# Moving the adapter's a-side, its product with x and the first state into the time in which W2 is prepared

## The chip, the cores and the metric

The kernel runs on one core of a Trainium2 chip. The metric is the time of one execution on the device in microseconds (us). Three runs of the kernel before gave 734.57, 734.01 and 733.67 us; the median is 734.01.

## The reference

Two layers with residuals, on x of shape (2, 1024, 256) and a condition of shape (2, 256):

```python
ae    = layernorm(cond) * ln_g + ln_b
h     = gelu(ae @ w1 + b1)                       # exact gelu, 256 wide
xw    = h @ w2 + b2                              # w2: 256 x 4096
a, b  = split(xw); each reshaped to (2, 256, 8)  # rank 8
layer = base_layer + einsum('bdr,bkr->bdk', a, b)
y     = 2 * x + x @ layer                        # the layer's own residual, and the outer one
h_t   = tanh(h_{t-1} @ Wh + y_t @ Wx + bias), 1024 steps, h_0 = cond
out   = y + h_t
```

All is float32. The recurrence is sequential: step t needs step t-1.

## The kernel before, in words

Products run in fp16. A float32 matrix is split into a rounded part ("high", made by ScalarE) and the rest ("low", made by VectorE as matrix minus high), and both parts are multiplied. Channels lie on the 128 partitions, in NM = 2 halves; the two batches NB = 2 lie in the columns. Time is cut into 32 blocks of 32 steps, each of two halves A and B of 16 steps. Every engine has one program written out in order; the engines meet through semaphores. There is no planner: the order in the code is the order on each engine.

The change lies in the part ahead of the first tanh, in which the adapter's weights are made. In order, as the lines of the kernel before number it:

- The condition is normalised, multiplied with w1 (line 468) and goes through the gelu (line 641, ScalarE). `hid_s` holds the result in two parts (line 854).
- W2 (4 MB) is loaded in eight pieces (q, k): q is a quarter of the 4096 columns (quarters 0 and 1 are a, 2 and 3 are b), k a half of its rows. For each piece ScalarE makes the high part (`w2_high`, line 634), VectorE the low part (`w2_low`, line 844), and TensorE multiplies eight times with each (line 483), summing onto a PSUM bank, `acc[0]`, that had been zeroed by a matmul (line 459) and seeded with b2 by VectorE (line 850). The last piece is prepared in two halves (7a, 7b). Piece 0 is prepared ahead of the gelu.
- Within this loop, ahead of piece 2, TensorE turns the first block of x (`turn_x`, line 309), and behind piece 3 ScalarE and VectorE split it into `x_s` (lines 654, 655, 865).
- Behind the loop ScalarE rounds base (line 657), gives the initial state h_0 in all forms that the recurrence reads (lines 574 to 584: `h_pre` twice, `p_f`, `h_rnd`, `h_f`), copies base into the bank where the layer will be summed (line 665), and rounds Wh and Wx (line 646).
- VectorE behind the loop makes base's low part (line 868), the state's low part (`chain_step(A, 0)`, line 744), then waits for all sums of W2 (`s_abcol`) and turns them into coefficients: two reductions (line 873), and for each side, b first, a rounded copy (line 880) and a rest (line 881), into `ab_st`. Then it makes the low parts of Wx and Wh (line 858), and between them splits x a (lines 886, 888).
- TensorE behind the loop multiplies x with base (line 503), turns b's coefficients (`turn_ab(1, 0)`, line 492), makes x a (line 514), turns a's (`turn_ab(0, 1)`), and adds (x a) b to the product with base (line 527) as soon as ScalarE has copied the turned b (line 671). That gives y of the first block (line 796, VectorE). Bias, state and y products (lines 339, 353, 342) fill the bank from which the first tanh reads, and VectorE copies seeds out of it (line 739).
- The first tanh is line 594 (its instruction is recorded at line 574). From there on 1023 further steps follow one another.

Three PSUM banks matter: `acc[0]` takes the sums of W2; `acc[1]` takes b2 turned and later x a; `p_f` takes the high-precision state that `chain_step` reads.

Of the kernel before, what the change touches and what calls it, by code (L numbers as in the profile page):

```python
# [34 lines left out]
P = 128  # L35
# [14 lines left out]
def cond_recurrence(nc, x, cond, base, w1, b1, w2, b2, ln_g, ln_b, wx, wh, b, out):  # L50
    ctx = ExitStack()
    with ctx:
# [238 lines left out]
        def _(pe):  # L291
# [161 lines left out]
            for k in range(NM):  # L453
# [5 lines left out]
            nc.tensor.matmul(acc[0][:, 64:64 + P], ident16[:, :], zeros[:, 0:P],  # L459
                             start=True, stop=True, skip_group_check=True).then_inc(s_b2turn, 1)  # L460
# [12 lines left out]
            pe.wait_ge(s_hid, 1)  # L473
            pe.wait_ge(s_b2seed, 1)
            for n, (q, k) in enumerate(W2_PIECES):
                if n == 2:
                    turn_x()
                for pw, ready in ((0, s_w2hi), (1, s_w2lo)):
                    pe.wait_ge(ready, n + 1 if n < len(W2_PIECES) - 1 else len(W2_PARTS))
                    for r in range(RANK):  # L480
                        c = 64 + (q * RANK + r) * 2 * NB
                        w = w2_s[:, pw, k, columns(q)].rearrange("p (d r) -> p r d", r=RANK)
                        last = nc.tensor.matmul(acc[0][:, c:c + 2 * NB], w[:, r, :],
                                                hid_s[:, k].rearrange("p s b -> p (s b)"),
                                                start=False, stop=True, skip_group_check=True)
            last.then_inc(s_abcol, 1)

            def turn_ab(side, bank):
# [6 lines left out]
                done.then_inc(s_abt, 1)  # L495

# [10 lines left out]
            pe.wait_ge(s_abst, 1)  # L507
            turn_ab(1, 0)
            pe.wait_ge(s_abst, 2)
            for bb in range(NB):  # L510
                rows = slice(bb * 4 * RANK, (bb + 1) * 4 * RANK)
                for ki in range(NM):
                    for px in range(2):
                        xa = nc.tensor.matmul(acc[1][rows, bb * BLOCK:(bb + 1) * BLOCK],
                                              ab_st[:, ki, bb].rearrange("p s r -> p (s r)"), x_s[:, px, ki, bb, :],
                                              start=ki + px == 0, stop=True, skip_group_check=True)
            xa.then_inc(s_xa, 1)
            turn_ab(0, 1)
            pe.sem_clear(s_xsplit)

            pe.wait_ge(s_abts, 1)
            pe.wait_ge(s_xahi, 1)
            for px in range(2):
# [416 lines left out]
```

## Time and profile before

| | us |
|---|---|
| median of 3 runs | 734.01 (733.67 to 734.57) |
| the profiled execution | 734.21 |
| its span in the profile | 732.4 |
| TensorE busy | 668.8 (91%) |
| ScalarE busy | 499.6 (68%) |
| VectorE busy | 282.1 (39%) |

The span is the time from the first to the last instruction that the hardware profiler records. Times inside the profile count from the start of the span. Busy shares are means over the whole span; the part that the change touches is the first 3% of it, and has shares of its own. PE is TensorE (PEld its weight loads), DVE VectorE, ACT ScalarE, SP the engine that issues most transfers. In a row, "idle before <- releaser" is the pause of that engine ahead of the instruction and the work that ended it. Where several instructions are merged in a row, its duration runs from the start of the first to the end of the last.

### The profile page before, as it was taken

Reading aid. Unit: us, or ns where it says so; the run is one execution under the profiler, and the core shown is the slowest. Engines: PE = TensorE matmul, PEld = TensorE weight load, DVE = VectorE, ACT = ScalarE, POOL = GpSimd, SP = SyncE. Lnnn points to the kernel's source line nnn. Section 1 sums busy time; section 2 is a strip of 40 time slices with the busy share of each in tenths; the row PEclk is TensorE's granted clock in tenths of the full one; section 3 lists DMA queues with packets and bytes.
Section 4 is the critical chain, followed back from the end, with each engine's and each line's share of the span. In section 5 each row is a group of like instructions: output and inputs, shape, how many; then the busy total and the mean of one; then the engine's idle time right before and its main releaser. Section 6 shows DMA issues by size and latency. Waiting matters only on the chain.

```text
span 732.4 us, 45930 instructions
## 1 busy us (share of the span) xinstructions
PE 668.8 (91%) x18809; PEld 631.8 (86%) x18809; DVE 282.1 (39%) x1548; ACT 499.6 (68%) x5151; POOL 6.2 (1%) x18
## 2 busy tenths in 40 slices
PE   6999999999999999999999999999999999999997
PEld 5888888888888888898888888888888888888886
DVE  6633333333333333333333333333343333333332
ACT  6766666666666666666666666666666666666665
POOL 3000000000000000000000000000000000000000
DMA  8000000000000000000000000000000000000000
GB/s 294 9 11 8 9 11 12 9 12 8 9 12 11 9 12 8 9 11 11 10 11 7 9 12 10 11 11 6 10 12 9 11 11 5 12 11 9 8 8 5
DMA packets 12261, 12.35 MB, mean 17 GB/s; under 512 B 1802, under 2 KB 11029, under 8 KB 12057
## 3 DMA queue, kind: packets, MB, share of 16 engines
q1 hardware_dynamic: 11979, 9.46, 4.3%
q8 instruction: 148, 2.42, 1.4%
q14 instruction: 56, 0.46, 0.2%
q0 software_dynamic: 64, 0.00, 0.0%
q10 hardware_dynamic: 14, 0.00, 0.0%
HBM read 7.36 MB, written 2.10 MB: 13 GB/s over the span
## 4 chain that ended last, share of the span: by engine, by line
PE 77%; ACT 16%; issue 5%; DVE 1%; DMA 1%; SPq 0%
PE acc L369 31%; PE acc L300 18%; ACT h_pre L574 15%; PE pre L369 8%; PE pre L300 6%; PE p_w L326 4%; PE pre L342 4%; PE p_w L314 3%; PE p_w L309 1%; DVE w_s L844 1%; PE pre L339 1%; DMA w_f<-w_dram 1%; PE p_w L468 0%; ACT lay_s L588 0%; PE p_w L503 0%
## 5 line engine op out<-in xcount | busy, mean ns | idle before, releaser
L574 ACT ACTIVATE h_pre<-pre 128x2 f16<-128x2 f32 x2046 | 240.7, 170 | 222.7 <-PE pre L369 220.7
L369 PEld LDWEIGHTS acc<-h_pre,wh_s 128*128 128x128 f16 x7161 | 275.6, 105 | 76.5 <-issue 60.3
L369 PE MATMUL acc<-h_pre,wh_s 128*128 128x2 f16 x7161 | 335.6, 166 | 0.0
L296 PEld LDWEIGHTS <-wh_s 128*128 128x128 f16 x3068 | 324.4, 106 | 12.1 <-DVE acc L739 0.4
L744 DVE TENSOR_TENSOR h_lo<-p_f,h_pre 128x4 f16<-128x4 f32 x1024 | 165.5, 162 | 436.6 <-ACT p_f L580 432.6
L369 PE MATMUL pre<-h_rnd,wh_s 128*128 128x2 f16 x3066 | 225.4, 166 | 0.0
L369 PE MATMUL acc<-h_lo,wh_s 128*128 128x2 f16 x3069 | 223.8, 165 | 0.0
L300 PE MATMUL acc<-h_pre,wh_s 128*128 128x2 f16 x1023 | 171.0, 167 | 54.7
L584 ACT ACTIVATE h_f<-acc 128x4 f32<-128x4 f32 x1023 | 186.3, 182 | 0.4 <-PE acc L369 0.4
L582 ACT ACTIVATE h_rnd<-acc 128x4 f16<-128x4 f32 x1021 | 172.5, 169 | 0.0
L300 PE MATMUL acc<-h_lo,wh_s 128*128 128x2 f16 x1023 | 167.2, 163 | 0.0
L300 PE MATMUL pre<-h_rnd,wh_s 128*128 128x2 f16 x1022 | 166.9, 163 | 0.0
L369 PEld LDWEIGHTS pre<-h_rnd,wh_s 128*128 128x128 f16 x3066 | 161.6, 105 | 0.0
L580 ACT ACTIVATE p_f<-acc 128x4 f32<-128x4 f32 x1022 | 161.5, 158 | 0.0
L369 PEld LDWEIGHTS acc<-h_lo,wh_s 128*128 128x128 f16 x3069 | 160.0, 104 | 0.1
L342 PE MATMUL pre<-y_s,wx_s 128*128 128x32 f16 x1024 | 59.8, 188 | 0.0
L326 PE MATMUL p_w<-x_s,lay_s 128*128 128x32 f16 x992 | 52.0, 188 | 0.0
L342 PEld LDWEIGHTS pre<-y_s,wx_s 128*128 128x128 f16 x1024 | 44.2, 105 | 0.1
L326 PEld LDWEIGHTS p_w<-x_s,lay_s 128*128 128x128 f16 x992 | 38.5, 104 | 0.0
L314 PE MATMUL p_w<-ident,o_sum 128*64 128x128 f32 x63 | 26.3, 418 | 0.0
L739 DVE COPY acc<-pre 128x32 f32<-128x32 f32 x128 | 25.3, 199 | 0.2 <-PE pre L353 0.2
L339 PE MATMUL pre<-ones,b_w 128*128 128x32 f16 x128 | 24.4, 192 | 0.0
(124 smaller groups left out, 213.8 us busy)
## 6 DMA issues: line engine op xcount, KB each, us to landing
w_f<-w_dram SPq DMA_DIRECT2D x8, 512.0 KB, 8.1
x_in<-x_dram SPq DMA_DIRECT2D x32, 64.0 KB, 2.3
out_dram<-o_row SPq DMA_DIRECT2D x63, 32.0 KB, 1.9
w_f<-w_dram SPq DMA_DIRECT2D x1, 256.0 KB, 4.9
base_f<-base_dram SPq DMA_DIRECT2D x1, 256.0 KB, 10.4
wh_f<-wh_dram SPq DMA_DIRECT2D x1, 256.0 KB, 10.6
wx_f<-wx_dram SPq DMA_DIRECT2D x1, 256.0 KB, 10.5
out_dram<-o_row SPq DMA_DIRECT2D x1, 30.0 KB, 2.2
```

The lines of the kernel that those rows point to most:

```text
L296: nc.tensor.ldweights(w, tile_position=(0, 0))
L300: return nc.tensor.add_instruction(mybir.InstMatmult(name=nc.get_next_instruction_name(), engine=pe.engine, start_tensor_calc=False, stop_ ...
L314: nc.tensor.transpose(p_w[0:HALF * COLS, 0:P], o_sum[:, :], ident[:, :]).then_inc(s_oturn, 1)
L326: last = nc.tensor.matmul(py[:, mo, bb, :], lay_s[:, pw, bb, ki, mo * P:(mo + 1) * P], x_s[:, px, ki, bb, :], start=(bb, mo, ki, pw, px) = ...
L339: last = nc.tensor.matmul(dst, b_w[:, out_channels], ones[:, :], start=True, stop=True, skip_group_check=True)
L342: last = nc.tensor.matmul(dst, wx_s[:, pw, ki, out_channels], y_s[:, py, t, ki, :], start=False, stop=True, skip_group_check=True)
L369: return nc.tensor.matmul(dst, wh_s[:, pw, ki, mo * P:(mo + 1) * P], h[:, par, ki, :], start=False, stop=True, skip_group_check=True)
L574: nc.scalar.activation(h_pre[:, n % 2, m, :], src, func, scale=scale).then_inc(s_hpre[(n // HALF) % 2], 1)
L580: nc.scalar.activation(p_f[:, 0:COLS], src, func, scale=scale).then_inc(s_hf[half], 1)
L582: nc.scalar.activation(h_rnd[:, n % 2].rearrange("p m b -> p (m b)"), src, func, scale=scale).then_inc(s_hrnd[half], 1)
L584: nc.scalar.activation(h_f[:, (n - 1) % BLOCK, :], src, func, scale=scale).then_inc(s_hkeep[half], 1)
L744: nc.vector.tensor_sub(h_lo[:, par].rearrange("p m b -> p (m b)"), p_f[:, 0:COLS], h_pre[:, par].rearrange("p m b -> p (m b)")).then_inc(s ...
```

## The change

- TensorE zeroes 64 columns in each of two banks, `acc[0]` and `p_f`, in place of 128 columns in `acc[0]`. Quarters 0 and 1 of W2 (a) sum onto `acc[0]`, quarters 2 and 3 (b) onto `p_f`. The seeds of b2 are four copies in place of two.
- ScalarE gives the initial state right behind the gelu, ahead of W2's piece 1, waiting for the seeds first; VectorE takes the state's low part ahead of its piece 1. TensorE waits for that before it writes W2's sums into `p_f`.
- VectorE makes a's coefficients (`coefficients(0)`) behind its piece 4, and the split of x a (`split_xa`) behind its piece 5.
- TensorE, ahead of piece 6, makes x a and turns a's coefficients (`first_side`). ScalarE copies the turned a (`keep_ab(0)`) behind its last piece of W2.
- Behind the loop VectorE makes b's coefficients alone; TensorE turns b's alone, and the products of line 527 wait for both copies and for both parts of x a at once.

```diff
@@ -456,8 +456,10 @@
...

             pe.wait_ge(s_ae, 1)
-            nc.tensor.matmul(acc[0][:, 64:64 + P], ident16[:, :], zeros[:, 0:P],
-                             start=True, stop=True, skip_group_check=True).then_inc(s_b2turn, 1)
+            for bank in (acc[0], p_f):
+                zeroed = nc.tensor.matmul(bank[:, 64:64 + P // 2], ident16[:, :], zeros[:, 0:P // 2],
+                                          start=True, stop=True, skip_group_check=True)
+            zeroed.then_inc(s_b2turn, 1)
             for k in range(NM):
                 marked = nc.tensor.matmul(pre[B][:, 1, k * D:(k + 1) * D], ident16[:, :], zeros, start=k == 0,
...
@@ -470,21 +472,6 @@
...


-            pe.wait_ge(s_hid, 1)
-            pe.wait_ge(s_b2seed, 1)
-            for n, (q, k) in enumerate(W2_PIECES):
-                if n == 2:
-                    turn_x()
-                for pw, ready in ((0, s_w2hi), (1, s_w2lo)):
-                    pe.wait_ge(ready, n + 1 if n < len(W2_PIECES) - 1 else len(W2_PARTS))
-                    for r in range(RANK):
-                        c = 64 + (q * RANK + r) * 2 * NB
-                        w = w2_s[:, pw, k, columns(q)].rearrange("p (d r) -> p r d", r=RANK)
-                        last = nc.tensor.matmul(acc[0][:, c:c + 2 * NB], w[:, r, :],
-                                                hid_s[:, k].rearrange("p s b -> p (s b)"),
-                                                start=False, stop=True, skip_group_check=True)
-            last.then_inc(s_abcol, 1)
-
             def turn_ab(side, bank):

...
@@ -493,6 +480,40 @@
...
                                             start=k == 0, stop=True, skip_group_check=True)
                 done.then_inc(s_abt, 1)
+
+            def first_side():
+
+                pe.wait_ge(s_xsplit, 1)
+                pe.wait_ge(s_abst, 1)
+                for bb in range(NB):
+                    rows = slice(bb * 4 * RANK, (bb + 1) * 4 * RANK)
+                    for ki in range(NM):
+                        for px in range(2):
+                            xa = nc.tensor.matmul(acc[1][rows, bb * BLOCK:(bb + 1) * BLOCK],
+                                                  ab_st[:, ki, bb].rearrange("p s r -> p (s r)"), x_s[:, px, ki, bb, :],
+                                                  start=ki + px == 0, stop=True, skip_group_check=True)
+                xa.then_inc(s_xa, 1)
+                turn_ab(0, 1)
+
+            pe.wait_ge(s_hid, 1)
+            pe.wait_ge(s_b2seed, 1)
+            for n, (q, k) in enumerate(W2_PIECES):
+                if n == 2:
+                    turn_x()
+                if n == 4:
+                    last.then_inc(s_abcol, 1)
+                    pe.wait_ge(s_hlo[A], 1)
+                if n == 6:
+                    first_side()
+                for pw, ready in ((0, s_w2hi), (1, s_w2lo)):
+                    pe.wait_ge(ready, n + 1 if n < len(W2_PIECES) - 1 else len(W2_PARTS))
+                    for r in range(RANK):
+                        c = 64 + (q % 2 * RANK + r) * 2 * NB
+                        w = w2_s[:, pw, k, columns(q)].rearrange("p (d r) -> p r d", r=RANK)
+                        last = nc.tensor.matmul((acc[0], p_f)[q // 2][:, c:c + 2 * NB], w[:, r, :],
+                                                hid_s[:, k].rearrange("p s b -> p (s b)"),
+                                                start=False, stop=True, skip_group_check=True)
+            last.then_inc(s_abcol, 1)

             py = p_w[:, P:2 * P].rearrange("p (m c) -> p m c", m=NM)
...
@@ -504,25 +525,13 @@
...
                                          start=mo + ki + pw + px == 0, stop=True, skip_group_check=True)

-            pe.wait_ge(s_abst, 1)
+            pe.wait_ge(s_abst, 2)
             turn_ab(1, 0)
-            pe.wait_ge(s_abst, 2)
-            for bb in range(NB):
-                rows = slice(bb * 4 * RANK, (bb + 1) * 4 * RANK)
-                for ki in range(NM):
-                    for px in range(2):
-                        xa = nc.tensor.matmul(acc[1][rows, bb * BLOCK:(bb + 1) * BLOCK],
-                                              ab_st[:, ki, bb].rearrange("p s r -> p (s r)"), x_s[:, px, ki, bb, :],
-                                              start=ki + px == 0, stop=True, skip_group_check=True)
-            xa.then_inc(s_xa, 1)
-            turn_ab(0, 1)
             pe.sem_clear(s_xsplit)

-            pe.wait_ge(s_abts, 1)
-            pe.wait_ge(s_xahi, 1)
+            pe.wait_ge(s_xas, 1)
+            pe.wait_ge(s_abts, 2)
             for px in range(2):
-                if px == 1:
-                    pe.wait_ge(s_xas, 1)
                 for mo in range(NM):
                     product = nc.tensor.matmul(py[:, mo, :], ab_t[:, 2 + mo, :],
...
@@ -533,7 +542,6 @@
...
                                  stop=True, skip_group_check=True)

-            pe.wait_ge(s_abts, 2)
             pe.wait_ge(s_bw, 16)
             input_products(A, [product for product in INPUT if product[1] is None])
...
@@ -640,12 +648,22 @@
...
                     last = nc.scalar.activation(dst, p_w[:, 256 + m * NB:256 + (m + 1) * NB], ACT.Gelu, bias=vec_c[:, 2, m:m + 1])
             last.then_inc(s_hidhi, 1)
+            act.wait_ge(s_condc, 1)
+            for m in range(NM):
+                give_pre(0, m, cond_c[:, m * NB:(m + 1) * NB], ACT.Copy, 1.0)
+            act.wait_ge(s_b2seed, 1)
+            give_h(0, cond_c[:, :], ACT.Copy, 1.0)

             def high(dst, src, s):
...
                                      src[:, :, :].rearrange("p k n -> p (k n)"), ACT.Copy,
                                      scale=SCALE).then_inc(s_hi, 1)
+
+            def keep_ab(side):
+                act.wait_ge(s_abt, side + 1)
+                nc.scalar.copy(ab_t[:, 2 * side:2 * side + 2, :].rearrange("p q d -> p (q d)"),
+                               pre[A][0:NB * 4 * RANK, 1 - side, 0:NM * P]).then_inc(s_abts, 1)

             for n in range(1, len(W2_PARTS)):
...
@@ -653,23 +671,17 @@
...
                     nc.scalar.copy(cols(x_f[:, :, :, :]), p_w[:, 0:P]).then_inc(s_xfree, 1)
                     nc.scalar.copy(x_s[:, 0], p_w[:, 0:P].rearrange("p (t m b) -> p m b t", m=NM, b=NB)).then_inc(s_xhi0, 1)
+            keep_ab(0)
             act.wait_ge(s_base, 16)
             nc.scalar.copy(base_s[:, 0].rearrange("p k n -> p (k n)"),
                            base_f[:, :, :].rearrange("p k n -> p (k n)")).then_inc(s_basehi, 1)
-            act.wait_ge(s_condc, 1)
-            for m in range(NM):
-                give_pre(0, m, cond_c[:, m * NB:(m + 1) * NB], ACT.Copy, 1.0)
-            give_h(0, cond_c[:, :], ACT.Copy, 1.0)
             act.wait_ge(s_mark, 1)
             for bb in range(NB):
...
             high(wh_s, wh_f, s_wh)
             high(wx_s, wx_f, s_wx)
-            for n, side in enumerate((1, 0)):
-                act.wait_ge(s_abt, n + 1)
-                nc.scalar.copy(ab_t[:, 2 * side:2 * side + 2, :].rearrange("p q d -> p (q d)"),
-                               pre[A][0:NB * 4 * RANK, n, 0:NM * P]).then_inc(s_abts, 1)
+            keep_ab(1)
             first_step()
             layer_high(0, 0)
...
@@ -844,10 +856,12 @@
...

             dve.wait_ge(s_b2turn, 1)
-            pab = acc[0][:, 64:64 + 4 * RANK * 2 * NB].rearrange("p (c s b) -> p s b c", s=2, b=NB)
+            pab = [bank[:, 64:64 + 2 * RANK * 2 * NB].rearrange("p (c s b) -> p s b c", s=2, b=NB) for bank in (acc[0], p_f)]
             b2_c = acc[1][:, 64:64 + 4 * RANK].rearrange("p (r q) -> p q r", q=4)
-            for bb in range(NB):
-                seeded = nc.vector.tensor_copy(pab[:, 1, bb].rearrange("p (q r) -> p q r", r=RANK), b2_c)
+            for side in range(2):
+                for bb in range(NB):
+                    seeded = nc.vector.tensor_copy(pab[side][:, 1, bb].rearrange("p (q r) -> p q r", r=RANK),
+                                                   b2_c[:, 2 * side:2 * side + 2])
             seeded.then_inc(s_b2seed, 1)
             w2_low(0)
...
@@ -858,34 +872,43 @@
...
                                                ALU.mult, ALU.subtract).then_inc(s_split, 1)

+            def coefficients(side):
+                dve.wait_ge(s_abcol, side + 1)
+                q = slice(2 * side, 2 * side + 2)
+                for bb in range(NB):
+                    last = nc.vector.tensor_reduce(ab_f[:, q, bb, :],
+                                                   pab[side][:, :, bb].rearrange("p s (q r) -> p q r s", r=RANK),
+                                                   mybir.AxisListType.X, ALU.add)
+                linked(last)
+                hi, lo = ((slice(0, 2), slice(2, 4)), (slice(0, 4, 2), slice(1, 4, 2)))[side]
+                st = ab_st[:, q].rearrange("p q b s r -> p (q b) s r")
+                full = ab_f[:, q].rearrange("p q b r -> p (q b) r").unsqueeze(2).broadcast_to([P, 2 * NB, 2, RANK])
+                linked(nc.vector.tensor_copy(st[:, :, hi, :], full))
+                nc.vector.tensor_sub(st[:, :, lo, :], full, st[:, :, hi, :]).then_inc(s_abst, 1)
+
+            def split_xa():
+                dve.wait_ge(s_xa, 1)
+                xa = acc[1][0:NB * 4 * RANK, 0:NB * BLOCK].rearrange("p (b t) -> p b t", b=NB)
+                nc.vector.tensor_copy(xa_s[:, 0], xa).then_inc(s_xahi, 1)
+                dve.wait_ge(s_xahi, 1)
+                nc.vector.tensor_sub(xa_s[:, 1], xa, xa_s[:, 0]).then_inc(s_xas, 1)
+
+            chain_step(A, 0)
             for n in range(1, len(W2_PARTS)):
                 w2_low(n)
...
                     dve.wait_ge(s_xhi0, 1)
                     nc.vector.tensor_sub(x_s[:, 1], px, x_s[:, 0]).then_inc(s_xsplit, 1)
+                if n == 4:
+                    coefficients(0)
+                if n == 5:
+                    split_xa()

             dve.wait_ge(s_basehi, 1)
             nc.vector.tensor_sub(base_s[:, 1].rearrange("p k n -> p (k n)"), base_f[:, :, :].rearrange("p k n -> p (k n)"),
                                  base_s[:, 0].rearrange("p k n -> p (k n)")).then_inc(s_baselo, 1)
-            chain_step(A, 0)
-            dve.wait_ge(s_abcol, 1)
-            for bb in range(NB):
-                last = nc.vector.tensor_reduce(ab_f[:, :, bb, :], pab[:, :, bb].rearrange("p s (q r) -> p q r s", r=RANK),
-                                               mybir.AxisListType.X, ALU.add)
-            linked(last)
-            for side, hi, lo in ((1, slice(0, 4, 2), slice(1, 4, 2)), (0, slice(0, 2), slice(2, 4))):
-                q = slice(2 * side, 2 * side + 2)
-                st = ab_st[:, q].rearrange("p q b s r -> p (q b) s r")
-                full = ab_f[:, q].rearrange("p q b r -> p (q b) r").unsqueeze(2).broadcast_to([P, 2 * NB, 2, RANK])
-                linked(nc.vector.tensor_copy(st[:, :, hi, :], full))
-                nc.vector.tensor_sub(st[:, :, lo, :], full, st[:, :, hi, :]).then_inc(s_abst, 1)
+            coefficients(1)
             low(wx_s, wx_f, 0, 2)
-
-            dve.wait_ge(s_xa, 1)
-            xa = acc[1][0:NB * 4 * RANK, 0:NB * BLOCK].rearrange("p (b t) -> p b t", b=NB)
-            nc.vector.tensor_copy(xa_s[:, 0], xa).then_inc(s_xahi, 1)
-            dve.wait_ge(s_xahi, 1)
-            nc.vector.tensor_sub(xa_s[:, 1], xa, xa_s[:, 0]).then_inc(s_xas, 1)
             low(wx_s, wx_f, 1, 2)
             low(wh_s, wh_f, 0, 1)
             dve.wait_ge(s_ymm, 1)
```

## Rows read from the trace of the kernel before

**Rows 1.** The chain of waits, first 40 us: start, length in us, work.
```profile
10.72 3.67 DVE w_s L844 x3
...
14.59 4.71 DVE w_s L844 x5
19.35 0.65 PE acc L483 x8
...
21.40 0.23 PE acc L514 x8
21.64 0.35 PE pre L492 x2
22.06 0.44 PE p_w L527 x4
...
24.33 0.24 ACT h_pre L574 x2
```

**Rows 2.** Busy time of each engine by stretches; PEclk is the granted clock.
```profile
15.00:20.00 5.00, 4.62 (x66) 4.20 (x65) 4.96 (x7) 4.53 (x12) 0.00 (x0) 1.00 0.64 217
20.00:25.00 5.00, 4.84 (x82) 3.68 (x83) 4.13 (x20) 2.65 (x11) 0.00 (x0) 1.00 0.01 3
```

**Rows 3.** Waits in the first 30 us: total, times, longest.
```profile
ACT w_s L634 <- DMA w_f<-w_dram: 2.2, 3, 1.8
...
DVE w_s L844 <- ACT w_s L634: 1.7, 2, 0.9
```

**Rows 4.** VectorE's timeline: start, length, line, tiles, [idle before <- releaser].
```profile
6.29 0.30 DVE L850 COPY acc<-acc 128x32 f32<-128x32 f32 x2 [0.38 <-PE acc L459]
7.51 1.32 DVE L844 TENSOR_TENSOR w_s<-w_f,w_s 128x1024 f16<-128x1024 f32 x1 [0.93 <-ACT w_s L634]
...
10.72 3.67 DVE L844 TENSOR_TENSOR w_s<-w_f,w_s 128x1024 f16<-128x1024 f32 x3 [0.77 <-ACT w_s L634]
...
15.73 1.22 DVE L844 TENSOR_TENSOR w_s<-w_f,w_s 128x1024 f16<-128x1024 f32 x1
16.87 1.22 DVE L844 TENSOR_TENSOR w_s<-w_f,w_s 128x1024 f16<-128x1024 f32 x1
...
18.60 0.68 DVE L844 TENSOR_TENSOR w_s<-w_f,w_s 128x512 f16<-128x512 f32 x1
...
19.81 0.15 DVE L744 TENSOR_TENSOR h_lo<-p_f,h_pre 128x4 f16<-128x4 f32 x1
20.03 0.36 DVE L873 TENSOR_REDUCE ab_f<-acc 128x32 f32<-128x64 f32 x2
...
20.79 0.19 DVE L880 CAST ab_st<-ab_f 128x64 f16<-128x64 f32 x1
...
21.69 0.22 DVE L886 CAST xa_s<-acc 64x64 f16<-64x64 f32 x1
...
22.09 0.41 DVE L858 SCALAR_TENSOR_TENSOR wx_s<-wx_f,wx_s 128x256 f16<-128x256 f32 x1
...
22.75 0.20 DVE L796 SCALAR_TENSOR_TENSOR y_s<-x_f,p_w 128x64 f16<-128x64 f32 x1
```

**Rows 5.** ScalarE's timeline, from the last pieces of W2 on.
```profile
17.02 1.14 ACT L634 CAST w_s<-w_f 128x512 f16<-128x512 f32 x2 [0.26 <-DMA w_f<-w_dram]
...
18.59 0.29 ACT L574 ACTIVATE h_pre<-cond_c 128x2 f16<-128x2 f32 x2
...
19.08 1.09 ACT L665 COPY pre<-base_f 128x512 f32<-128x512 f32 x2
...
20.64 0.61 ACT L646 ACTIVATE wx_s<-wx_f 128x512 f16<-128x512 f32 x1
21.44 0.36 ACT L671 CAST ab_t<-pre 64x256 f16<-64x256 f32 x1 [0.19 <-PE pre L492]
```

**Rows 6.** The timeline of all engines, two rows of TensorE.
```profile
19.34 0.56 PEld L483 LDWEIGHTS acc<-hid_s,w_s 128*128 128x128 f16 x8 [0.16 <-DVE w_s L844]
...
21.33 0.30 PE L514 MATMUL acc<-x_s,ab_st 128*32 128x32 f16 x8
```

## Prediction

> **What bounds the kernel now.** Three views were read, in this order.
>
> First the chain of waits, the work that ended last, in order of time [rows 1]. From 24.33 us on it is the recurrence, 1023 further tanh steps one after the other: (732.4 - 24.33) / 1023 = 0.692 us a step, and no line of that stretch is touched. So the change can only move the start of the first tanh, and what it moves there appears once, undiminished, at the end. Ahead of it the reader is to see one long run of VectorE: three pieces of W2 from 10.72 us, then (behind the split of x) five from 14.59 to 19.30 us. These are the fp16 remainders of W2 (line 844). Then TensorE takes over, almost to the end.
>
> Second the table by stretches, to see whether VectorE there is really without a gap [rows 2]: from 15 to 20 us it works 4.96 of 5.00 us, more than TensorE (4.62) and ScalarE (4.53). The granted clock is 1.00 in both stretches, so TensorE's clock has no part in this. The waits of the first 30 us say the same [rows 3]: line 844 waits for ScalarE's rounded halves twice, 1.7 us together, and both are over at 10.72 us (0.93 before piece 0, 0.77 before piece 1). ScalarE waits for W2's transfers three times, 2.2 us in all and 1.8 of it at once, but VectorE runs behind ScalarE by the second half: ScalarE ends the last piece at 17.02 + 1.14 = 18.16 us [rows 5], VectorE at 18.60 + 0.68 = 19.28 [rows 4].
>
> Third the timelines of VectorE, ScalarE and TensorE, for durations and for the distance from one start to the next [rows 4 to 6].
>
> So before the change the second half of W2 is paced by VectorE, not by the transfers. Whatever is put into VectorE's queue between the pieces delays the last piece by its full length, unless something else goes from the same stretch. That is the question to be put to each edit.
>
> **The change part by part.**
>
> *Initial state behind the gelu.* The five small ScalarE instructions (two h_pre, p_f, h_rnd, h_f) leave the place after base's rounding and stand in front of W2's piece 1. They take 18.59 to 19.08 us, 0.49 us [rows 5]. The wait that they bring along, for the seeds of b2, is long over (6.29 + 0.30 us before, a little more now [rows 4]). Behind them on ScalarE are piece 1 and all later pieces, and for piece 1 VectorE is waiting (its 0.77 us gap [rows 4]): the piece starts at 11.21 instead of 10.72. From there to 19.2 us VectorE has no gap to take this up. +0.49; with such a gap it would be 0. The low part h_lo (line 744, 0.15 us) moves into that same gap, as p_f is written about 0.2 us after the gelu: nothing.
>
> *b's sums in their own bank.* One 128-column matmul becomes two of 64, and two seed copies become four. VectorE then waits 0.93 us for piece 0 [rows 4], which hides two more copies (the two of before take 0.30): nothing. Without that cover, +0.3.
>
> *Coefficients a after piece 4* (VectorE, 2 reductions, 1 copy, 1 subtraction). In the old place one side with its reductions takes from 20.03 to 20.79 us, 0.76, as start to next start [rows 4]. What they wait for, TensorE's sums of pieces 0 to 3, takes 0.65 us [rows 1] behind VectorE's piece 3, while VectorE still has x's split and the 1.22 us of piece 4 to do: no stall. The reductions are half as long now (128x16 from 32 elements), which no row shows. The upper end is 0.76. The lower one takes two operations as short as h_lo (0.15 and about 0.1 for the second) in the place of 0.36: 0.63. I take 0.72, near the row of the same operation. The Trainium skill (VectorE: DVE Perf Modes, The TRN2 errata) prices an operation out of PSUM at 120 cycles plus one per element at 0.96 GHz: 192 ns for 64 elements and 158 ns for 32. By that difference of 34 ns each, 0.07 us for the two, this part would be 0.69 and the whole sum 0.03 lower; the rows of before, with 0.36 for two overlapping ones of 64, cannot say whether half the elements save that much.
>
> *x a and its split after piece 5.* The new stall is here. VectorE's split waits for x a; TensorE makes x a only after the products of piece 5 with its low half; and these need VectorE's piece 5. So VectorE can hide nothing behind that wait: pieces 6, 7a, 7b and base's remainder all stand behind it in VectorE's queue, and TensorE waits for these. The length: a piece runs 1.22 us but the next starts after 1.14 [rows 4], so waiting for its end costs 0.08; VectorE's end to TensorE's start 0.06 (19.28 to 19.34 [rows 6]); eight products of the low half 0.65, eight of x a 0.23 [rows 1]; to VectorE 0.06 (21.33 + 0.30 to 21.69 [rows 4, 6]). Together 1.08. If x a's first weights slide well under the eight products it is 1.02, and with x a's whole 0.30 from rows 6 it is 1.15. I take 1.08. Then the split itself, from 21.69 to 22.09 [rows 4], 0.40.
>
> The last piece of W2 thus comes 0.49 + 0.72 + 1.08 + 0.40 = 2.69 us later, at about 21.97 us.
>
> *What goes after the last piece.* TensorE loses x a and one pair of turns there, 0.23 + 0.35 = 0.58 us of the chain [rows 1]. Not all of it comes back: base's product (16 matmuls) and the turn of b stay, and ScalarE's copy of the turned b, which ended at 21.44 + 0.36 = 21.80 [rows 5], becomes what the products of line 527 wait for. They start near 21.9 instead of 22.06, counted from the last piece as before. They then no longer stop halfway for the low part of x a, and end about 0.2 us sooner. VectorE is free sooner too: its split of x a is gone from between the pieces of wx, and its first piece of wx no longer waits for ScalarE (which ended wx at 21.25 [rows 5]). So y's high part starts when line 527 is done, near 22.35, not behind wh at 22.75 [rows 4]. TensorE has fourteen small products between line 527 and line 342, which now stand closer to y, so line 342 may gain a little less; the last piece of wh and the two products behind it gain 0.40. Bounds: 0.16 (only the start of line 527 moves) and 0.58 (all that TensorE loses). I take 0.40.
>
> ScalarE has one new wait behind the W2 pieces, for the turned a, and behind it base's rounding, the copies into pre[B], wh and wx. VectorE's piece 5 starts at 15.73 + 0.49 + 0.72 = 16.94 and ends at 18.16 us; with 0.06 + 0.65 + 0.23 + 0.35 a is turned near 19.45. The queue behind it needs 0.36 for the copy, 1.09 for pre[B] and three times about 0.61 for base, wh and wx (wx's row) [rows 5], so base is ready near 20.4 and wx near 22.7. VectorE wants base at 21.9 and, behind b's coefficients, wx past 23 us. Hidden.
>
> Sum: 2.69 - 0.40 = +2.29 us. The profiled execution took 734.21 us (span 732.4, 1.8 around it), so 736.5 in its terms. It lay 0.2 above the median of the runs shown, 734.01, and against that the forecast is 736.3. With all terms at their low ends it is 0.49 + 0.63 + 1.02 + 0.40 - 0.58 = +1.96, at their high ends 0.49 + 0.76 + 1.15 + 0.40 - 0.16 = +2.64.
>
> **The rivals.**
>
> *The load sets the pace (faster).* Then the insertions sit in gaps of the load, and the shortened tail is all that shows: 0.40 off, 733.6. For it: ScalarE does wait for W2's transfers in the second half, 2.2 - 1.8 = 0.4 us in two waits [rows 3], 0.26 of it before piece 7a [rows 5]. Against it: these gaps are ScalarE's, and VectorE runs over a microsecond behind. It decides only if VectorE would have idle time of 2.29 us in that stretch; the table leaves it 0.04 of 5 us. Chance 0.05.
>
> *The wait for x a is not there, or is covered* (TensorE's products of piece 5 run close behind VectorE's writing, or VectorE's stall overlaps with something I count twice). Then 1.08 goes: +1.21, 735.2. For it: TensorE reaches the high half of piece 5 well before VectorE ends. Against it: the low half needs the whole piece. Chance 0.10.
>
> *No change at the first step:* another input, say wx or the bias, releases it and the delay is swallowed: 734.0. Against it: the chain runs through line 844 with no slack, and ScalarE rounds wx at 20.64 us without a wait [rows 5], so that load is no bound. Chance 0.04.
>
> *TensorE becomes late as well.* The eight products of x a and the two turns stand in front of pieces 6 and 7. If TensorE doesn't catch up, the last low half finds eight more products ahead of it: another 0.5, 736.8. For it: TensorE works 4.62 of 5 us there. Against it: while VectorE does piece 6 (1.22 us) TensorE has only the turns (0.35) and eight products (0.65) to do. Chance 0.09.
>
> **How the numbers follow.** The forecast has 0.72. Its own range is 1.96 to 2.64 above, from 734.01: 735.97 to 736.65, and with the scatter of the runs before (733.67 to 734.57) 735.6 to 737.0. To hold 8 in 10 with what I may have sized wrongly, 735.1 to 737.1, which takes in the second and fourth rival. About 0.2%, 1.47 us, is what a measurement of this kernel tells from no change; slower begins at 735.48. The forecast and the fourth rival lie above, all but 0.01: 0.80. Within: the second rival and the third: 0.14. Faster: the first and that 0.01, for a gain that I don't see: 0.06.
>
> **What would show it.** In the profile after: line 844's piece 1 at about 11.2 us; VectorE idle for 1.0 us before the copy of xa_s, released by TensorE's x a; the last piece of W2 ending near 22.0 us; the products of line 527 released by ScalarE's copy of ab_t; the first tanh near 26.6 us. The forecast is wrong if VectorE shows no idle time between piece 5 and the split, if the first tanh starts before 25.8 us, or if the steps behind it no longer take 0.692 us.

## The result

The changed kernel took 736.29 us (median of 13 runs), the kernel before 734.40 us (13 runs beside them): 1.89 us more. The ratio, which is estimated from all the runs and not from the two medians, is 1.0028 with a 95% interval of 1.0021 to 1.0035: 2.06 us more, between 1.5 and 2.6. The profiled execution took 736.39 us, its span is 734.6 us. The first tanh starts at 26.50 us in place of 24.33 [rows 1], 2.17 us later, and the steps behind it take (734.6 - 26.50) / 1023 = 0.692 us, as before. So the whole difference lies ahead of the first tanh.

The chain of waits of the changed kernel, first 40 us (start, length in us, work):

```profile
3.62 8.83 DMA w_f<-w_dram
...
16.90 1.15 DVE w_s L856
18.10 0.65 PE p_f L513 x8
18.74 0.27 PE acc L492 x8
19.04 0.23 DVE xa_s L892
19.29 0.22 DVE xa_s L894
19.50 2.35 DVE w_s L856 x3
21.90 0.65 PE p_f L513 x8
...
26.50 0.23 ACT h_pre L582 x2
```

Its first line here is the transfer of piece 3, which landed at 3.62 + 8.83 = 12.45 us: up to that piece the load set the pace in this execution. Behind it, in the kernel before, came one run of five pieces on VectorE [rows 1]. Now the chain leaves VectorE behind piece 5, goes through TensorE's low products and x a, and comes back to VectorE for the split; only then do the last three parts of W2 follow. The table by stretches shows the same as a loss of work (as in [rows 2]: the stretch and its length, the busy us of TensorE's matmuls, its weight loads, VectorE, ScalarE and GpSimd, each with its number of instructions, then TensorE's granted clock, the share of the DMA engines and GB/s):

```profile
15.00:20.00 5.00, 3.92 (x58) 3.44 (x57) 3.90 (x9) 3.86 (x6) 0.00 (x0) 1.00 0.67 228
```

VectorE falls from 4.96 of 5 us to 3.90 between 15 and 20 us, at the same granted clock. Its timeline names the pause:

```profile
16.13 0.28 DVE L879 TENSOR_REDUCE ab_f<-acc 128x16 f32<-128x32 f32 x2
...
16.82 1.22 DVE L856 TENSOR_TENSOR w_s<-w_f,w_s 128x1024 f16<-128x1024 f32 x1
19.04 0.22 DVE L892 CAST xa_s<-acc 64x64 f16<-64x64 f32 x1 [1.00 <-PE acc L492]
...
19.43 2.41 DVE L856 TENSOR_TENSOR w_s<-w_f,w_s 128x1024 f16<-128x1024 f32 x3
...
22.58 0.29 DVE L879 TENSOR_REDUCE ab_f<-p_f 128x16 f32<-128x32 f32 x2
```

The reader is to see the 1.00 us in brackets: VectorE has done piece 5 and stands still until TensorE has made x a. From the start of the reductions to that of piece 5 it is 16.82 - 16.13 = 0.69 us; from the start of the split to that of piece 6, 19.43 - 19.04 = 0.39.

One thing does not compare with the profile of before at all. The waits of the first 30 us (total, times, longest):

```profile
ACT w_s L642 <- DMA w_f<-w_dram: 2.7, 6, 1.1
...
DVE w_s L856 <- ACT w_s L642: 1.3, 1, 1.3
```

ScalarE waited for W2's transfers six times, not three [rows 3]. In this execution the gelu came 0.64 us sooner than in the profiled one of before (hid_s at 9.15 in place of 9.79 us) and W2's pieces landed later, behind an unchanged order of loads: ScalarE's rounding of 7a, which waited for its transfer in both, starts at 17.78 us, before at 17.02 [rows 5]. So what the initial state costs ahead of piece 1 cannot be read from these two profiles. That is why a pair of kernels with only two of the eight pieces loaded was run (below). By that pair the first tanh comes 16.60 us after hid_s in the changed kernel; here it comes 26.50 - 9.15 = 17.35 us after it. The earlier gelu (0.64) and the later load (0.75) nearly cancel, and it is by this chance that the two profiles lie 2.17 us apart, close to what the pair gives.

### The profile page after: what moved, and what is told of

Read it like the earlier page. It is cut to its first block, busy times and chain, and to the rows that moved or that the text cites. A ratio compares the mean times of both kernels' runs of the same rounds, so it can differ in the third digit from the quotient of the medians.

```text
span 734.6 us, 45937 instructions
## 1 busy us (share of the span) xinstructions
PE 668.8 (91%) x18810; PEld 631.9 (86%) x18810; DVE 282.7 (38%) x1552; ACT 499.9 (68%) x5151; POOL 6.2 (1%) x18
## 4 chain that ended last, share of the span: by engine, by line
PE 77%; ACT 15%; issue 5%; DMA 1%; DVE 1%; SPq 0%
PE acc L369 31%; PE acc L300 18%; ACT h_pre L582 14%; PE pre L369 8%; PE pre L300 6%; PE p_w L326 4%; PE pre L342 4%; PE p_w L314 3%; PE p_w L309 1%; DMA w_f<-w_dram 1%; DVE w_s L856 1%; PE pre L339 1%; PE p_f L513 0%; SPq L230 0%; ACT lay_s L596 0%
```

## The experiments

**Is it VectorE's queue, or the load?** Both kernels with only two of W2's eight pieces loaded; all eight are then made from the numbers of these two, so a and b are not those of the reference. The edit in either:

```diff
-            for n in range(1, len(W2_PIECES)):
+            for n in range(1, 2):
                 load_w2(n)
...
-                nc.scalar.copy(w2_s[:, 0, k, part], w2_f[:, k, part]).then_inc(s_w2hi, 1)
+                nc.scalar.copy(w2_s[:, 0, k, part], w2_f[:, k, columns(0, d0, d1)]).then_inc(s_w2hi, 1)
```

(and so in VectorE's subtraction; ScalarE waits for the piece that is read, and x's first block is loaded behind piece 1 in place of piece 3). Expected of the kernel before:

> The kernel before, with pieces 2 to 7 of W2 not loaded: their high and low parts are made from the numbers of pieces 0 and 1, all other work as before. So no transfer can pace the pieces. The load of w1 meets less traffic and the gelu may come up to 1 us sooner. If VectorE paces the pieces, the distance from piece 1 to the last piece stays 8.5 us (10.72 to 19.28) and the time falls only by what the gelu comes sooner: 733.0 to 734.0. If the transfers pace them, that distance shrinks as well.

and of the changed one:

> The changed kernel with the same omission. If the change costs what VectorE's queue says, with the initial state a full 0.49 us, it stays slower than the same omission in the kernel before by 0.49 + 0.69 + 1.00 + 0.39 - 0.4 = 2.2 us. If the cost in the complete kernel comes from the transfers, the difference is under 1 us here.

Measured: 733.88 and 735.93 us, on the same chip, 2.05 apart. Against the complete kernel before, beside them at 734.18, the first is 0.9993 (0.9984 to 1.0002): without the load the kernel before is not measurably faster, and its gelu came no sooner (hid_s at 9.95 us, with all loads at 9.79), which the expectation had held possible. Here the steps can be read one by one, counted from hid_s, which starts at 9.95 and 9.76 us. The kernel before with two loads, VectorE and ScalarE:

```profile
9.95 0.16 DVE L854 TENSOR_TENSOR hid_s<-hid,hid_s 128x4 f16<-128x4 f32 x1 [0.95 <-ACT hid L641]
...
10.88 1.40 DVE L844 TENSOR_TENSOR w_s<-w_f,w_s 128x1024 f16<-128x1024 f32 x1 [0.77 <-ACT w_s L634]
...
14.48 0.28 DVE L865 TENSOR_TENSOR x_s<-p_w,x_s 128x128 f16<-128x128 f32 x1
14.76 4.70 DVE L844 TENSOR_TENSOR w_s<-w_f,w_s 128x1024 f16<-128x1024 f32 x5
19.37 0.68 DVE L868 TENSOR_TENSOR base_s<-base_f,base_s 128x512 f16<-128x512 f32 x1
...
24.49 0.23 ACT L574 ACTIVATE h_pre<-pre 128x2 f16<-128x2 f32 x2 [1.94 <-DVE acc L739]
```

From the start of piece 1 to the end of the last it is 14.76 + 4.70 - 10.88 = 8.58 us; with all loads it was 19.28 - 10.72 = 8.56 [rows 4]. So in that execution of the kernel before VectorE paced the pieces, and the load did not. The changed kernel with two loads, the same rows:

```profile
9.76 0.16 DVE L868 TENSOR_TENSOR hid_s<-hid,hid_s 128x4 f16<-128x4 f32 x1 [0.95 <-ACT hid L649]
...
11.15 1.23 DVE L856 TENSOR_TENSOR w_s<-w_f,w_s 128x1024 f16<-128x1024 f32 x1 [0.99 <-ACT w_s L642]
...
14.57 0.28 DVE L901 TENSOR_TENSOR x_s<-p_w,x_s 128x128 f16<-128x128 f32 x1
...
16.68 1.22 DVE L856 TENSOR_TENSOR w_s<-w_f,w_s 128x1024 f16<-128x1024 f32 x1
18.90 0.22 DVE L892 CAST xa_s<-acc 64x64 f16<-64x64 f32 x1 [1.00 <-PE acc L492]
...
19.29 2.41 DVE L856 TENSOR_TENSOR w_s<-w_f,w_s 128x1024 f16<-128x1024 f32 x3
...
21.62 0.68 DVE L908 TENSOR_TENSOR base_s<-base_f,base_s 128x512 f16<-128x512 f32 x1
...
26.36 0.24 ACT L582 ACTIVATE h_pre<-pre 128x2 f16<-128x2 f32 x2 [2.14 <-DVE acc L751]
```

| from hid_s, us | before | changed | difference | step alone | predicted |
|---|---|---|---|---|---|
| piece 1 starts | 0.93 | 1.39 | 0.46 | | 0.49 |
| split of x starts | 4.53 | 4.81 | 0.28 | 0.28 | 0.49 |
| a's coefficients (15.99 to 16.68) | | | | 0.69 | 0.72 |
| wait for x a (16.68 + 1.14 to 18.90) | | | | 1.08 | 1.08 |
| split of x a (18.90 to 19.29) | | | | 0.39 | 0.40 |
| base's low part starts | 9.42 | 11.86 | 2.44 | 2.44 | 2.69 |
| first tanh starts | 14.54 | 16.60 | 2.06 | -0.38 | -0.40 |

2.06 us by the traces, counted from hid_s, and 2.05 by the times. (The two profiled executions took 734.37 and 736.30 us, 1.93 apart; hid_s came 0.19 us sooner in the second.) The theory that the load carries the cost would have left under 1 us here, and is out. One row is off: the state costs 0.46 us at piece 1 but only 0.28 at x's split. Between the two lies nothing but pieces 1 to 3, and piece 1 takes 1.40 us in the kernel before and 1.23 in the changed one.

**What makes piece 1 long?** GpSimd works on the bias in those microseconds. Its last operation there, in the kernel before with two loads:

```profile
10.53 0.67 POOL L286 TENSOR_TENSOR b_parts<-b_rest,b_parts 1x256 f16<-1x256 f32 x1
```

and in the changed one:

```profile
10.33 0.67 POOL L286 TENSOR_TENSOR b_parts<-b_rest,b_parts 1x256 f16<-1x256 f32 x1
```

In the first it lies beside piece 1, which runs from 10.88; in the second it is over at 11.00, before piece 1 begins at 11.15. Three kernels with two loads tell this apart. The initial state moved alone:

```diff
             last.then_inc(s_hidhi, 1)
+            act.wait_ge(s_condc, 1)
+            for m in range(NM):
+                give_pre(0, m, cond_c[:, m * NB:(m + 1) * NB], ACT.Copy, 1.0)
+            give_h(0, cond_c[:, :], ACT.Copy, 1.0)
...
+            chain_step(A, 0)
             for n in range(1, len(W2_PARTS)):
                 w2_low(n)
```

(and both taken from their old places).

> The kernel before with pieces 2 to 7 of W2 not loaded, and of the change only the move of the initial state and its low part behind the gelu. By the sum of the prediction (five ScalarE instructions ahead of piece 1) it is 0.49 us slower than the same omission without the move. The rival, seen in the pair with two loads: GpSimd's last bias operation lies beside VectorE's piece 1 in the kernel before (1.40 us) and not beside the later one of the changed kernel (1.23), so that 0.17 to 0.2 us come back: 0.28 us slower, with piece 1 at 1.23 and x's split 0.28 us later, counted from hid_s.

GpSimd's five operations replaced by `memset(b_parts, 0.0)`, which leaves the bias out:

> The kernel before with pieces 2 to 7 of W2 not loaded and the bias left out: GpSimd's five operations on the bias are one early write of zeros. If GpSimd slows VectorE's pieces 0 and 1, piece 0 falls from 1.35 and piece 1 from 1.40 us to 1.22, x's split comes 0.2 us sooner after hid_s, and the time falls by 0.2 us against the same kernel with the bias (733.7). If piece 1 is long for another reason, as the first behind a wait, it stays 1.40 us and the time does not move.

And both:

> Both together: two loads, no GpSimd work on the bias, initial state behind the gelu. If GpSimd accounts for the difference, the move now costs its full 0.49 us against the kernel without the bias (x's split 0.49 us later after hid_s). If not, it costs 0.28 us here too.

Times, on one chip: 734.15, 733.79 and 734.20 us. VectorE's rows, first the state moved alone, with GpSimd's work:

```profile
9.35 0.16 DVE L854 TENSOR_TENSOR hid_s<-hid,hid_s 128x4 f16<-128x4 f32 x1 [0.95 <-ACT hid L641]
...
14.16 0.28 DVE L866 TENSOR_TENSOR x_s<-p_w,x_s 128x128 f16<-128x128 f32 x1
```

then the state in its old place, without GpSimd's work:

```profile
9.50 0.16 DVE L850 TENSOR_TENSOR hid_s<-hid,hid_s 128x4 f16<-128x4 f32 x1 [1.06 <-ACT hid L637]
10.43 1.23 DVE L840 TENSOR_TENSOR w_s<-w_f,w_s 128x1024 f16<-128x1024 f32 x1 [0.77 <-ACT w_s L630]
...
13.85 0.28 DVE L861 TENSOR_TENSOR x_s<-p_w,x_s 128x128 f16<-128x128 f32 x1
```

and both changed:

```profile
9.48 0.17 DVE L850 TENSOR_TENSOR hid_s<-hid,hid_s 128x4 f16<-128x4 f32 x1 [1.03 <-ACT hid L637]
...
14.29 0.28 DVE L862 TENSOR_TENSOR x_s<-p_w,x_s 128x128 f16<-128x128 f32 x1
```

From hid_s to x's split it is 4.53 us in the kernel before with two loads, 4.81 with the state moved, 4.35 without GpSimd, and 4.81 with both. The move costs 4.81 - 4.53 = 0.28 us beside GpSimd's work and 4.81 - 4.35 = 0.46 without it; the times say 734.20 - 733.79 = 0.41 for the latter. For the former they show nothing: the kernel before with two loads ran on another chip than these three, and both it and the kernel with the state moved stand at 0.9993 of the kernel before beside them. So the 0.28 here and the 0.18 that follows are seen in the traces alone. GpSimd's work costs 0.18 us where piece 1 meets it, and nothing where the state has pushed piece 1 out of its way. That it was the first piece behind a wait is no explanation: in the kernel without GpSimd's work piece 1 still waits 0.77 us and then takes 1.23. Nor does GpSimd's write of zeros, which stands in for the five operations, slow a piece: it lies from 7.04 to 7.77 us in that kernel, beside piece 0, which starts at 7.21 and takes 1.23 too. The Trainium skill (SBUF — State Buffer, Who interferes with whom) says that a VectorE instruction with two inputs in SBUF contends with a GpSimd instruction that reads SBUF; W2's subtractions and the bias operations are such a pair, and these runs agree, with 1.40 against 1.23 us.

**Where is the wait for x a repaid?** The changed kernel, with the split of x a moved out of the loop:

```diff
-                if n == 5:
-                    split_xa()
...
             coefficients(1)
+            split_xa()
             low(wx_s, wx_f, 0, 2)
```

> The changed kernel with one edit: VectorE's split of x a stands behind b's coefficients instead of behind piece 5 of W2. TensorE still makes x a ahead of piece 6. If the wait for x a and the split lie on the path that sets the end (1.00 us of idle VectorE and 0.39 us of split in the profile of the changed kernel, and behind b's coefficients 0.55 us of idle time to take the split up), the last piece of W2 comes 1.4 us sooner and the time falls by 1.4 us, to about 734.9. If the transfers of W2 or TensorE pace the second half instead, VectorE only waits elsewhere, and less than 0.5 us comes back: 735.8 or more.

Measured: 734.60 us, 1.0008 of the kernel before (0.9999 to 1.0017). By the ratios 0.0020 of 734 us came back, 1.5 us give or take some 0.8, as the wait and the split together (1.47) say. Not all of it passed the whole way, though: against the changed kernel with two loads, base's low part starts 11.86 - (19.65 - 9.24) = 1.45 us sooner after hid_s, the first tanh 16.60 - (24.56 - 9.24) = 1.28. A new wait stands between. VectorE's timeline:

```profile
16.17 3.56 DVE L856 TENSOR_TENSOR w_s<-w_f,w_s 128x1024 f16<-128x1024 f32 x4
...
20.76 0.29 DVE L879 TENSOR_REDUCE ab_f<-p_f 128x16 f32<-128x32 f32 x2 [0.42 <-PE p_f L513]
```

and TensorE's:

```profile
18.63 2.10 PE L513 MATMUL p_f<-hid_s,w_s 128*128 128x4 f16 x32
```

VectorE now does four parts in a row, and TensorE, with x a and the turns in front, does the 32 products of pieces 6 and 7 without a pause and is the late one: VectorE waits 0.42 us for the last sums. In the changed kernel that wait is 0.14 us (22.44 to 22.58).

**Is the place of the initial state the cost?** The changed kernel, with the state's five instructions and its low part behind the splits of x in place of ahead of piece 1:

```diff
                     nc.scalar.copy(x_s[:, 0], ...).then_inc(s_xhi0, 1)
+                    first_state()
...
                     nc.vector.tensor_sub(x_s[:, 1], px, x_s[:, 0]).then_inc(s_xsplit, 1)
+                    chain_step(A, 0)
```

> The changed kernel with one edit: the initial state and its low part stand behind the splits of the first block of x instead of ahead of piece 1 of W2. If VectorE paces the pieces from piece 1 on, the 0.49 us of the five ScalarE instructions come back, less about 0.1 us for the low part, which now stands between two pieces: 0.4 us, to 735.9. If the transfers pace pieces 1 to 3, as in the one profile of the changed kernel, where ScalarE waits for a transfer ahead of each of them behind the state, then nothing comes back: 736.3, or 0.1 more.

Measured: 736.13 us, 1.0027 (1.0017 to 1.0037): nothing that can be told from the changed kernel's 1.0028. But the reason is neither of the two expected. VectorE's timeline has:

```profile
14.68 1.22 DVE L859 TENSOR_TENSOR w_s<-w_f,w_s 128x1024 f16<-128x1024 f32 x1 [0.40 <-ACT w_s L642]
```

An in-between place: the five instructions now stand on ScalarE ahead of piece 4, and VectorE, which has caught up by then, waits 0.40 us for that piece. Piece 4 starts 14.68 - 9.42 = 5.26 us after hid_s, in the changed kernel with two loads 14.85 - 9.76 = 5.09, in the kernel before with two loads 14.76 - 9.95 = 4.81. So the 0.28 us were not saved: moved to a place where ScalarE is as close, the state and its low part cost 0.45. In this execution ScalarE waited for no transfer behind piece 0, so the load had no part in it; in the profiled one of the changed kernel it had.

**Can the idea be made to pay?** The split behind b's coefficients, and b's sums in the first bank of pre[A], so that state and low part can stay in their old places:

```diff
-            for bank in (acc[0], p_f):
+            for bank in (acc[0][:, 64:64 + P // 2], pre[A][:, 0, 64:64 + P // 2]):
```

> The changed kernel with the split of x a behind b's coefficients, and b's sums in the first bank of pre[A] in place of p_f, so that the initial state and its low part can stay where the kernel before has them (behind base's rounding, and behind base's low part on VectorE). Against the changed kernel with only the split moved (734.6) the state's 0.3 us come back: 734.3, which is the kernel before within what can be measured. What is left then is a's coefficients between the pieces (0.69) against the shorter tail.

Measured: 735.09 us beside a kernel before at 734.84, 1.0002 (0.9993 to 1.0011). The tie was expected, but not its inside. Base's low part does start 0.30 us sooner after hid_s than with the split alone (10.11 for 10.41), and the first tanh only 0.05 (15.27 for 15.32). That is 0.73 us more than in the kernel before (14.54), which the ratio's interval still allows (up to 0.0011 of 734 us, 0.8). VectorE's timeline:

```profile
21.11 0.29 DVE L878 TENSOR_REDUCE ab_f<-pre 128x16 f32<-128x32 f32 x2 [0.35 <-PE pre L512]
...
22.56 0.76 DVE L871 SCALAR_TENSOR_TENSOR wx_s<-wx_f,wx_s 128x256 f16<-128x256 f32 x2 [0.30 <-ACT wx_s L653]
```

TensorE is late again (0.35), and now ScalarE too: its copy of the turned a stands ahead of base, the state, wh and wx and waits for TensorE, so wx comes 0.30 late. The next kernel takes both away: b is turned inside base's products, ahead of the last four, a behind them (21.69 us, the last four from 21.36), and a is copied last. The state and its low part stay in their old places. (The expectation below puts both turns ahead of the last four; the code does so for b alone.)

```diff
+                        if (mo, ki, pw, px) == (1, 1, 0, 0):
+                            pe.wait_ge(s_abst, 2)
+                            turn_ab(1, 0)
                         nc.tensor.matmul(py[:, mo, :], base_s[:, pw, ki, mo * P:(mo + 1) * P],
...
+            turn_ab(0, 1)
             pe.sem_clear(s_xsplit)
```

> The kernel own_bank with two more moves. On TensorE only x a stands ahead of piece 6; a's coefficients are turned behind b's (into p_f), and both turns stand inside base's products, ahead of the last four, as soon as b's coefficients are there. On ScalarE the copy of the turned a goes behind that of the turned b, so base, the copies into pre[B], wh and wx no longer wait for TensorE. If what own_bank lost again behind the last piece lay in TensorE's queue (VectorE waiting 0.35 us for the sums of W2) and ScalarE's (0.30 us for wx), both waits shrink, y comes 0.6 us sooner than in own_bank and the time falls by 0.6 us, to the kernel before or 0.1 us under it. If they lay elsewhere, it stays at own_bank's ratio to the kernel before, 1.0002, or above.

Measured: 734.12 us beside 734.43, 1.0001 (0.9992 to 1.0010). Both waits are gone from VectorE's rows, and from hid_s to the first tanh it is 24.07 - 9.23 = 14.84 us, 0.43 less than in own_bank (0.6 was expected) and 0.30 more than in the kernel before with two loads (14.54). The times do not show the 0.43: the ratio went from 1.0002 to 1.0001. What is left is a's coefficients between the pieces against the shorter tail: base's low part starts 19.34 - 9.23 = 10.11 us after hid_s, 0.69 later than in the kernel before with two loads (9.42), which is what the coefficients alone take. Last, the bias loaded first, so that GpSimd is out of piece 1's way; in the kernel before:

```diff
+            pool.dma_start(b_row[:, :], b.rearrange("(a n) -> a n", a=1)).then_inc(s_b, 16)
             nc.gpsimd.memset(ident[:, :], 0.0).then_inc(s_ident, 1)
```

> The kernel before with one edit: GpSimd issues the load of the bias first of all, ahead of its writes of constants, so that its five operations on the bias should end ahead of VectorE's piece 1. If they are what makes piece 1 long, it falls from 1.40 to 1.23 us and the first tanh comes 0.17 us sooner, counted from hid_s: 0.02% less, under what the times can tell. If the load lands no sooner, nothing moves.

and in the kernel above:

> turn_inside with the bias loaded early: 0.17 us below turn_inside if GpSimd's work lies beside piece 1 there too, so 0.1 to 0.3 us below the kernel before, the most that the idea of the change with its waits mended seems to give.

Measured: 1.0001 (0.9992 to 1.0010) and 1.0002 (0.9993 to 1.0011). The first one's VectorE:

```profile
6.93 1.56 DVE L844 TENSOR_TENSOR w_s<-w_f,w_s 128x1024 f16<-128x1024 f32 x1
...
10.23 1.22 DVE L844 TENSOR_TENSOR w_s<-w_f,w_s 128x1024 f16<-128x1024 f32 x1 [0.77 <-ACT w_s L634]
```

and ScalarE:

```profile
10.63 1.05 ACT L634 CAST w_s<-w_f 128x1024 f16<-128x1024 f32 x1 [0.43 <-DMA w_f<-w_dram]
```

Piece 1 is short, as expected (1.22), and piece 0, which has time to spare, is long (1.56): GpSimd's last subtraction now lies beside it. But ScalarE waited 0.43 us for the transfer of piece 2, and the first tanh came no sooner after hid_s but later (24.51 - 9.30 = 15.21 us, in the profile of before 14.54). In the second ScalarE waited 0.64 us for piece 1 already, and the first tanh came 25.06 - 9.31 = 15.75 us after hid_s, in turn_inside 14.84. In both executions the load was ahead, and 0.17 us is less than the ratios can tell: what the early bias is worth stays open. No version beat the kernel before measurably.

## Why the prediction was right, and which step was not

The forecast was 736.3 and the time is 736.29 us. That it fits to 0.01 is luck: the change is +1.89 us (+2.05 with two loads) where +2.29 was worked out, and more runs of the kernel before stand at 734.40, not 734.01; the two errors cancel. The interval of the ratio, 1.5 to 2.6 us, holds 2.29 as well, so it is the rows of the pair with two loads, and not the times, that show which step was too large. One sum of the range is off: with the scatter of the runs before, the upper end is 734.57 + 2.64 = 737.2, not 737.0; nothing hangs on it.

- **What paces the second half of W2.** VectorE's queue, as forecast: with the load taken away the difference stayed (2.05). The rival that the load sets the pace, and that the kernel gets faster, is out for the change. Yet its ground was nearer than "over a microsecond" said: ScalarE ended piece 6 at 15.72 + 1.05 = 16.77 us in the kernel before, and VectorE began it at 16.87 [rows 4]. ScalarE's row there:

```profile
15.72 1.05 ACT L634 CAST w_s<-w_f 128x1024 f16<-128x1024 f32 x1 [0.22 <-DMA w_f<-w_dram]
```

The microsecond was between the ends of the last part. The load is that close behind, and in some executions it is ahead, as the six waits in the profile of the changed kernel show.
- **Initial state, +0.49. This step failed.** It was sized as five instructions in front of piece 1 and no slack behind, and at piece 1 that held (0.46). But it took piece 1 as an operation of one length. Piece 1 was slowed by GpSimd, and the move pushed it out of that: 0.28 at x's split. The row was there, [rows 4]: three pieces in 3.67 us from 10.72, where two starts 1.14 apart and a last piece of 1.22, the figures used further on, make 3.50. Of the 0.23 us by which the sum, 2.29, is larger than the 2.06 of the pair with two loads, this term is 0.21.
- **b's sums in their own bank, 0.** Right as far as seen: piece 0 still waits 0.75 us for ScalarE behind the four seed copies in the changed kernel with two loads. In the complete one it follows them at once (6.92 us), and VectorE then waits 0.95 us for the gelu.
- **a's coefficients, 0.72:** 0.69. The reductions at half the length take 0.28 us for two in place of 0.36, so the lower figure, 0.69, which the prediction worked out beside its own, is the one that the trace shows; base's low part in turn_inside says 0.69 as well.
- **Wait for x a, 1.08, and split, 0.40:** 1.08 and 0.39, and split_behind_b gave back 1.5 us in the times. The rival that this wait is covered is out.
- **The tail, -0.40:** -0.38. The products of line 527 (line 536 of the changed kernel) were indeed released by ScalarE's copy, y behind them (24.91):

```profile
24.50 0.37 PE L536 MATMUL p_w<-xa_s,ab_t 64*128 64x64 f16 x4 [0.55 <-ACT ab_t L665]
```

- **TensorE late as well:** not in the changed kernel, where VectorE's stall gave TensorE its time. Once the stall was taken out, it came: 0.42 us in split_behind_b, where the changed kernel has 0.14.

The difference of 1.89 us between the medians, the 2.06 of the ratio and the 2.05 with two loads are not told apart by these times; the kernel before itself stood at 734.18, 734.84 and 734.43 us on the three chips of the experiments. Why the gelu comes up to 0.7 us apart between executions (hid_s at 9.79 us in the profile of before, 9.15 in that of the changed kernel, 9.89 in own_bank, with the order of loads unchanged) was not settled.

## What to carry to other kernels

Find the engine that paces the stretch, and charge it in full for everything that is put into its queue; a wait there costs the whole round trip through the other engine, here 1.08 of some 2 us, while the same split behind b's coefficients, where that engine has a pause, costs a fraction of it (1.28 of 1.47 us came back at the first tanh). Filling another engine's idle time pays only as far as the next one behind it is not as close: here ScalarE, TensorE and the load all stood within half a microsecond of VectorE, and each mended wait brought up the next. And when an instruction is moved in time, ask not only what stands behind it but also what runs beside it before and after.

## What the runs showed of the hardware that was not expected

VectorE's subtraction of a piece (two inputs in SBUF) has no single price here, and a GpSimd subtraction on one partition is enough to change it. Alone it takes 1.23 us (no_pool). With 0.32 us of that GpSimd operation beside it (10.88 to 11.20, before_two_loads) it takes 1.40; with 0.48 us (6.93 to 7.41, bias_early) 1.56; with 0.61 us (6.97 to 7.58, turn_inside_bias) 1.69. Beside GpSimd's other operations it loses less (piece 0 in the kernel before: 1.32 [rows 4]), but there GpSimd pays. Its rounding of the bias beside piece 0 in the kernel before with two loads:

```profile
8.46 0.80 POOL L283 CAST b_parts<-b_row 1x256 f16<-1x256 f32 x1
```

and with the bias loaded early, before any piece:

```profile
5.08 0.39 POOL L283 CAST b_parts<-b_row 1x256 f16<-1x256 f32 x1
```

0.80 against 0.39 us for the same 256 numbers on one partition.
